# Moving four inverse roots from GpSimd to ScalarE in a gated-attention and expert kernel, with three small edits of its loop

### What is the reference?

```python
def reference(x, ctx, igate_w, igate_b, fgate_w, fgate_b, ln_scale, Wr, br, W1, b1, W2, b2):
    # x, ctx: (8, 256, 256)
    x = x + mlstm(layernorm(x), ctx, ctx)        # per batch, 8 heads of 32
    x = x + experts(layernorm(x))                # 2048 tokens, 8 experts, top 2, capacity 512
    return x

def mlstm(q, k, v):                              # one batch
    ifg = concatenate([q, k, v], axis=-1)
    ig, fg = (ifg @ igate_w.T + igate_b).T, (ifg @ fgate_w.T + fgate_b).T
    cs = cumsum(log_sigmoid(fg), axis=1)
    log_D = where(tril, cs[:, :, None] - cs[:, None, :], -inf) + ig[:, None, :]
    top = max(log_D, axis=-1, keepdims=True)
    C = einsum('hsd,htd->hst', qh, kh) / sqrt(32) * exp(log_D - top)
    n = maximum(abs(C.sum(-1, keepdims=True)), exp(-top))
    h = einsum('hst,htd->hsd', C / (n + 1e-6), vh)
    return layernorm(h, eps=1e-5) * ln_scale

def experts(x):
    logits = x @ Wr + br
    topv, topi = top_k(logits, 2);  gates = softmax(topv)
    # each expert takes its first 512 tokens in order
    h = gelu(xg @ W1 + b1);  out = h @ W2 + b2   # (8, 512, 1024), (8, 512, 256)
    return scatter_add(out * gate)
```

### Which lines change?

The inverse roots of the first normalisation leave GpSimd and become a logarithm and an exponential on ScalarE, placed among its copies: the first ahead of them, the others behind the copies of tiles 3, 6 and 10. VectorE normalises the third group ahead of the statistics of the fourth. The matmuls that hold the clock are fewer in the gate stage (5 instead of 7 and 3) and absent behind the rankings of two late steps (5 each); 5 are new ahead of the loop's first step. In the loop the inverse root of batch 6's second normalisation is taken one step later in ScalarE's order.

```diff
--- before.py
+++ after.py
@@ -350,13 +350,6 @@
             nc.gpsimd.memset(tri[:, :], 1.0)
             nc.gpsimd.memset(stri[:, :], float(E))
 
-            def rstd_x(g):
-                sl = slice(g * LDG, (g + 1) * LDG)
-                pool.wait_ge(x_stats, g + 1)
-                link(nc.gpsimd.tensor_scalar(rs_x[:, sl], mv_x[:, sl, 1], LN_EPS, None, ALU.add))
-                nc.gpsimd.tensor_tensor(rs_x[:, sl], rs_x[:, sl], eps_half[:, 0:LDG], ALU.pow).then_inc(x_rstd, 1)
-
-            rstd_x(0)
             nc.gpsimd.memset(ones_b[:, :], float(E))
             nc.gpsimd.memset(ones[:, :], 1.0)
             nc.gpsimd.memset(last_row[:, :], 0.0)
@@ -364,9 +357,6 @@
             link(nc.gpsimd.memset(pad_row[:, :], 0.0))
             nc.gpsimd.affine_select(out=tri[:, :], in_=tri[:, :], compare_op=ALU.is_ge, fill=0.0,
                                     base=0, pattern=[[1, P]], channel_multiplier=-1)
-            rstd_x(1)
-            rstd_x(2)
-            rstd_x(3)
             nc.gpsimd.affine_select(out=last_row[:, :], in_=last_row[:, :], compare_op=ALU.not_equal, fill=1.0,
                                     base=1 - P, pattern=[[0, P]], channel_multiplier=1)
             nc.gpsimd.affine_select(out=mask[:, :], in_=mask[:, :], compare_op=ALU.is_ge, fill=MASKED,
@@ -524,11 +514,26 @@
                     act.wait_ge(w_in[j], 16)
                     nc.scalar.activation(w_hi[0][:, j, :], w_raw[:, j, :], ACT.Copy).then_inc(w_hi_ready, 1)
 
+            def inverse_root(rs, var):
+
+                link(nc.scalar.activation(rs, var, ACT.Ln, bias=ln_eps[:, 0:1]))
+                return nc.scalar.activation(rs, rs, ACT.Exp, scale=-0.5)
+
+            def rstd_x(g):
+
+                sl = slice(g * LDG, (g + 1) * LDG)
+                act.wait_ge(x_stats, g + 1)
+                inverse_root(rs_x[:, sl], mv_x[:, sl, 1]).then_inc(x_rstd, 1)
+
+            act.wait_ge(consts, 1)
+            rstd_x(0)
             for t in range(NT):
                 act.wait_ge(xc_turned, t + 1)
                 nc.scalar.activation(xcT[:, t, :, :], turn_bank(t), ACT.Copy).then_inc(xc_copied, 1)
                 if t % LDG == 0 and t >= 2 * LDG:
                     gates_copy(t // LDG - 2)
+                if t in (3, 6, 10):
+                    rstd_x((t + 1) // 4 + (t % 4 != 3))
             gates_copy(NG - 2)
             gates_copy(NG - 1)
             diag_queries(0)
@@ -547,13 +552,6 @@
             nc.scalar.activation(kfac[:, :], kfac[:, :], ACT.Exp).then_inc(factors_ready, 1)
             first_high(range(5, PIECES))
 
-            act.wait_ge(consts, 2)
-
-            def inverse_root(rs, mv):
-
-                link(nc.scalar.activation(rs[:, :], mv[:, :, 1], ACT.Ln, bias=ln_eps[:, 0:1]))
-                return nc.scalar.activation(rs[:, :], rs[:, :], ACT.Exp, scale=-0.5)
-
             def pair_exp(b):
 
                 act.wait_ge(topped, b + 1)
@@ -577,10 +575,9 @@
                     nc.scalar.activation(oT_sb[:, :], ps_o[:, :], ACT.Copy).then_inc(oT_copied, 1)
                 if (b := batch_at(step, 6)) is not None and b <= 5:
                     pair_exp(b)
-                if (b := batch_at(step, 3)) == NBATCH - 2:
+                if (b := batch_at(step, 4)) == NBATCH - 2:
                     act.wait_ge(x1_stats, b + 1)
-                    act.wait_ge(row_ready, b)
-                    inverse_root(rs_1, mv_1).then_inc(rs_1_ready, 1)
+                    inverse_root(rs_1[:, :], mv_1[:, :, 1]).then_inc(rs_1_ready, 1)
                 if (b := batch_at(step, 4)) is not None and b < NBATCH - 1:
                     act.wait_ge(x1_rstd, b + 1)
                     if b >= ROWS:
@@ -618,11 +615,11 @@
                     nc.scalar.activation(rowT[:, :, :], ps_r.rearrange("p (k s) -> p k s", k=KC), ACT.Copy).then_inc(rowT_ready, 1)
                 if (b := batch_at(step, 2)) == NBATCH - 1:
                     act.wait_ge(h_stats, b + 1)
-                    inverse_root(rs_h, mv_h).then_inc(h_rstd, 1)
+                    inverse_root(rs_h[:, :], mv_h[:, :, 1]).then_inc(h_rstd, 1)
                 if (b := batch_at(step, 3)) == NBATCH - 1:
                     act.wait_ge(x1_stats, b + 1)
                     act.wait_ge(row_ready, b)
-                    inverse_root(rs_1, mv_1).then_inc(rs_1_ready, 1)
+                    inverse_root(rs_1[:, :], mv_1[:, :, 1]).then_inc(rs_1_ready, 1)
                 if (b := batch_at(step, 5)) is not None and b >= 6:
                     pair_exp(b)
             nc.scalar.preload_act_table_set("gelu_and_others")
@@ -705,8 +702,8 @@
             link(nc.vector.tensor_copy(gw_v[:, :, :], ps_t[:, 4 * w:6 * w].rearrange("p (k n) -> p k n", k=KC)))
             nc.vector.tensor_tensor(gw_all[:, KC:2 * KC, 0:w], ps_t[:, 2 * w:4 * w].rearrange("p (k n) -> p k n", k=KC),
                                     gw_v[:, :, :], ALU.add).then_inc(gw_ready, 1)
+            tokens_normed(2)
             tokens_stats(3)
-            tokens_normed(2)
             tokens_normed(3)
             dve.wait_ge(gates_done, NG)
             dve.wait_ge(small_in, 16 * NSMALL)
@@ -996,9 +993,7 @@
             pe.wait_ge(consts, 1)
             for t in range(NT):
                 if t == LDG:
-                    warm_clock(7, ps_o[:, :])
-                if t == 2 * LDG:
-                    warm_clock(3, ps_o[:, :])
+                    warm_clock(5, ps_o[:, :])
                 turn(t)
                 if t == 5:
                     turn_weights()
@@ -1103,6 +1098,7 @@
                 last.then_inc(o_done, 1)
 
             log_decay(0)
+            keep_clock(5, ps_o[:, :])
             for step in range(STEPS):
                 if 0 <= step - 1 < UNITS:
                     attend(step - 1)
@@ -1128,8 +1124,6 @@
                         keep_clock(13 if b == NBATCH - 2 else 4, ps_s[:, 0:512])
                 if (b := batch_at(step, 6)) is not None:
                     ranks(b)
-                    if UNITS <= step < UNITS + 4:
-                        keep_clock(5, ps_s[:, 0:512])
                 if (b := batch_at(step, 6)) is not None and b + 1 < NBATCH:
                     pe.wait_ge(f_taken, min(b + 3, NBATCH))
                     counts(b)
```

### What did one profiled run look like?

How to read it: one execution, slowest core, us unless ns; L and a number is a source line. 1 busy time by engine, 2 the same in 40 slices (tenths; PEclk the granted TensorE clock), 3 DMA queues, 4 the chain that set the end, 5 groups by cost and what they waited for, 6 DMA issues and landing times.

```text
span 355.8 us, 6816 instructions
## 1 busy us (share of the span) xinstructions
PE 327.5 (92%) x2402; PEld 264.6 (74%) x2402; DVE 225.5 (63%) x540; ACT 197.4 (55%) x391; POOL 201.4 (57%) x273
## 2 busy tenths in 40 slices
PE   8788799899999988989999999999999999999960
PEld 3555376687787754458999999999999999998960
DVE  6863847989999876026664766656757666595320
ACT  1356546585787632137756657566666666666400
POOL 3380802337866645707924865748659557684660
PEclk9999969999999999999999999999999999999995
DMA  6970491002221217385344454544535532000110
GB/s 192 308 238 0 134 337 34 29 31 92 91 75 47 86 52 223 120 266 172 128 162 141 127 180 135 164 150 127 167 128 159 176 118 59 29 17 21 52 67 1
DMA packets 34377, 43.03 MB, mean 121 GB/s; under 512 B 4482, under 2 KB 27728, under 8 KB 34216
## 3 DMA queue, kind: packets, MB, share of 16 engines
q1 hardware_dynamic: 28648, 32.84, 29.0%
q0 software_dynamic: 4608, 9.53, 7.9%
q10 hardware_dynamic: 1088, 0.24, 0.3%
HBM read 30.71 MB, written 14.81 MB: 128 GB/s over the span
## 4 chain that ended last, share of the span: by engine, by line
PE 67%; DVE 13%; POOL 6%; issue 6%; ACT 3%; DMA 1%; SPq 0%; POOLq 0%; DVEq 0%; ACTq 0%
PE ps_s L1196 25%; PE ps_a L1213 11%; PE ps_f L1213 6%; PE ps_o L1213 6%; POOL slots L420 3%; PE ps_s L989 3%; PE ps_o L1067 3%; PE ps_x L1175 2%; PE ps_a L1227 2%; DVE stat_x L674 2%; PE ps_a L1053 1%; PE ps_a L1056 1%; PE ps_f L977 1%; DVE xn L685 1%; PE ps_x L1102 1%
## 5 line engine op out<-in xcount | busy, mean ns | idle before, releaser
L644 ACT ACTIVATE g_f<-ps_s,b_cols 128x512 f32<-128x512 f32 x64 | 44.0, 688 | 61.7 <-PE ps_s L1196 61.5
L912 DVE TENSOR_TENSOR w_lo<-w_raw,w_hi 128x512 fp32r<-128x512 f32 x56 | 42.5, 758 | 55.6 <-ACT w_hi L650 55.5
L474 POOL DMA_INDIRECT acc<-out_dram,token x32 | 36.0, 1127 | 29.1 <-DMA out_dram<-res,token 20.9
L919 DVE TENSOR_TENSOR g_lo<-g_f,g_hi 128x512 fp32r<-128x512 f32 x64 | 48.7, 762 | 4.8 <-ACT g_hi L654 4.8
L1196 PE MATMUL ps_s<-x_hi,w_hi 128*128 128x512 f32 x128 | 51.0, 399 | 0.3 <-DVE x_lo L876 0.3
L484 POOL DMA_INDIRECT out_dram<-res,token x32 | 33.7, 1052 | 30.6 <-DVE res L903 23.7
L1196 PE MATMUL ps_s<-x_lo,w_hi 128*128 128x512 f32 x128 | 50.4, 393 | 0.0
L1196 PE MATMUL ps_s<-x_hi,w_lo 128*128 128x512 f32 x128 | 50.3, 393 | 0.0
L420 POOL DMA_INDIRECT slots<-row,slot_i x32 | 32.7, 1023 | 23.6 <-DVE slot_i L784 13.4
L654 ACT ACTIVATE g_hi<-g_f 128x512 fp32r<-128x512 f32 x64 | 39.8, 622 | 0.3
L650 ACT ACTIVATE w_hi<-w_raw 128x512 fp32r<-128x512 f32 x56 | 34.8, 622 | 0.0
(11 more groups left out here) (230 smaller groups left out, 780.5 us busy)
## 6 DMA issues: line engine op xcount, KB each, us to landing
w_raw<-in_L_ffn_W_dram SPq DMA_DIRECT2D x64, 256.0 KB, 3.0
slots<-pad_row SPq DMA_DIRECT2D x1, 4160.0 KB, 16.2
xg<-slots SPq DMA_DIRECT2D x7, 520.0 KB, 4.6
x_all<-in_x_dram SPq DMA_DIRECT2D x4, 512.0 KB, 9.6
c_all<-in_ctx_dram SPq DMA_DIRECT2D x4, 512.0 KB, 10.0
out_dram<-x_all SPq DMA_DIRECT2D x8, 256.0 KB, 2.3
b_b<-in_L_ffn_b_dram SPq DMA_DIRECT2D x1, 1024.0 KB, 7.3
xg<-slots SPq DMA_DIRECT2D x4, 130.0 KB, 2.4
```

What stands on the lines that cost most here:

```text
L474: nc.gpsimd.indirect_dma_start(acc[:, t, :], None, out_rows, bass.IndirectOffsetOnAxis(ap=token[:, e % 3, t:t + 1], axis=0), bounds_check= ...
L644: nc.scalar.activation(g_f[:, g % 3, :], ps_s[:, (g % 2) * CAP:(g % 2 + 1) * CAP], ACT.Gelu, bias=b1_cols[:, g:g + 1]).then_inc(gelu_done, 1)
L912: nc.vector.tensor_tensor(w_lo[(e + 1) % 2][:, j, :], w_raw[:, j, :], w_hi[(e + 1) % 2][:, j, :].bitcast(F32), ALU.subtract).then_inc(w_lo ...
L919: nc.vector.tensor_tensor(g_lo[:, g % HJ, :], g_f[:, g % 3, :], g_hi[:, g % HJ, :].bitcast(F32), ALU.subtract).then_inc(g_lo_ready, 1)
```

### How fast was the old version?

| | before |
|---|---|
| time, median of 3 runs | 357.84 us (357.68 to 358.18) |
| the profiled execution | 357.51 us, span 355.8 us |
| mean granted TensorE clock | 0.979 |
| TensorE busy | 327.5 us (92%) |
| VectorE busy | 225.5 us (63%) |
| ScalarE busy | 197.4 us (55%) |
| GpSimd busy | 201.4 us (57%) |

### Faster or slower?

New time over old: 0.9866, so faster.

The changed kernel takes 351.84 us (median of 3 runs, 351.24 to 354.37) against 357.84 us before. The medians are 6.0 us apart; the ratio, 0.9866 with a 95% interval of 0.9833 to 0.9899, stands for 4.8 us (3.6 to 6.0), so the change is faster, by less than 2%. Medians and ranges count every run, ratios leave out runs over 1.5% above the fastest of the same kernel. The profiled execution took 351.84 us, its span is 350.1 us.

What follows compares the result with a forecast made beforehand. The kernel was taken as one dependent sequence of gate stage, 21-step loop and unchanged experts, so only the experts' earlier start counts. Terms 1.5 + 2.7 + 1.3 = 5.5 us gave 352.3 us, range 351.2 to 355.4.

Steps and rivals of the forecast that it cites:

- The gate stage: Gate stage ahead of the loop: roots moved to ScalarE and the third group normalised earlier, gains partly overlapping, 1.5 us.
- the swallowed gain: Gate stage: the first handover from GpSimd to ScalarE, about 0.8 us, is probably swallowed by the wait for the context load.
- the price of nothing for the dropped matmuls: Gate stage: the forecast's 1.5 us counts handovers and the third group's order, with no term for clock-holding matmuls removed there.
- The loop's start: Ahead of the loop's first step: five added matmuls fill TensorE's 1.10 us idle stretch; if they hold the clock, 2.7 us.
- half of a low stretch can return: Loop's start: 5.50 us of dense matmul work run at clock 0.50; half of that returns, 2.7 us.
- the forecast's condition: Loop's start: the 2.7 us return only if the five added matmuls hold the clock through TensorE's idle stretch.
- The forecast's other branch: Loop's start: if the clock falls all the same despite the five matmuls, the kernel takes about 355 us.
- The loop's end: Last steps: batch 6's root one step later no longer blocks ScalarE's copy of the last attention output, 1.3 us.
- The ten matmuls dropped: Late loop steps: the ten matmuls stand behind the rankings, and dropping them frees nothing on the path.
- adverse case: Clock falls at loop's start and in last steps, roots block ScalarE's gate-stage copies: all gains eaten, 359 us; slower 0.03.

### Why was the prediction right in its sum and wrong in two of its terms?

The main cause of the gain is that three stretches ahead of the experts became shorter: the gate stage by 2.63 us and the loop's start by 1.36 us in the trace of the measured run, and the way behind the last attention output's copy by 1.40 us. The experts are unchanged at 199.3 us. Together with 0.3 us in the scatters and loads behind the loop and 0.05 us lost in the loop's middle this makes the 5.65 us between the two traces. The forecast was 5.5 us, to 352.3 us, and 351.84 us was measured, 6.0 us under the kernel before. Those are three runs: when the changed kernel was run six more times later, the medians were 3.7 us apart (353.35 against 357.02 us), with a ratio of 0.9874 (0.9829 to 0.992), and the 5.5 us lie within both intervals.

**The gate stage, forecast 1.5 us, measured 2.63 us.** The forecast took 0.8 us for each handover from GpSimd's add and power to ScalarE's logarithm and exponential, let the first one be swallowed by the wait for the context load, and gave the matmuls dropped in this stage no price. Two steps failed.

The first is the swallowed gain. TensorE's first transposition moved from 10.43 to 8.88 us, 1.55 us earlier: the load was not what it waited for. VectorE's first normalisation starts 0.83 us earlier (8.21 instead of 9.04 us), which is the root, and its first operation took 0.50 us instead of 1.29:

```profile
9.04 2.30 DVE L685 TENSOR_SCALAR xn<-x_all,mv_x,rs_x 128x256 f32<-128x256 f32 x4 [1.25 <-POOL rs_x L357]
10.43 0.41 PE L956 MATMUL ps_s<-ident,c_all 128*128 128x128 f32 x2 [1.31 <-issue]
```

All four operations of that normalisation took 2.30 us before and 1.47 after. GpSimd's fills, which now run earlier, may be a part of that: in the one trace with the fills put back beside the normalisation it took 1.84 us, in eight with early fills 1.38 to 1.62. By what way a fill would lengthen it, no run here shows.

The second is the price of nothing for the dropped matmuls. The stage ends 11.5 us after the third group's first transposition in both traces (20.28 to 31.75 us, 17.66 to 29.12 us). Between the first gate product and that transposition the kernel before had three of the matmuls placed to hold the clock, 0.82 us, and a wait of 0.21 us; after the change it has neither, and 1.03 of the 2.63 us are there. The remaining 1.59 us are the gate product's earlier start: it waits for weights that VectorE folds behind the third group's statistics, and with the first two groups normalised earlier these began at 14.26 instead of 15.85 us. With the dropped matmuls put back, these three took 1.46 us on that path and the stage ended at 32.17 us, where in four traces with no further edit in this stage, and with the clock fallen too, it ended at 30.58 to 30.82 us. Dropping the three needed the new order as well: with the fourth group's statistics alone put back ahead of the third group's normalisation, TensorE waited 0.83 us for it, and the stage ended at 31.34 us. What moving the roots to ScalarE is worth by itself stays open, since no run puts the roots back on GpSimd and leaves the rest.

**But the gate stage's gain depends on the execution.** When the changed kernel was profiled again, the clock was granted at 0.76 on average from 15 to 22 us, and the stage ended only 0.93 us earlier than before. Of nine traces with the roots on ScalarE seven show that fall, three of them with a further edit in this stage; the kernel before does not have it in its one trace. Putting the removed matmuls of this stage back did not prevent it: the clock was again 0.76 there. The forecast did not foresee a fall of the clock at this place at all. What lets it fall there was not found.

**The loop's start, forecast 2.7 us, measured 1.36 us.** The fall it starts from is in the trace of before: the clock is 1.00 from 43.4 to 43.9 us, the first part of the idle stretch, and 0.50 from there to 50.7 us. That half of a low stretch can return is an estimate from the 0.50 of the earlier trace rows, and the same trace bears it out: sixteen matmuls of the attention output took 1.98 us at 0.50 and 1.09 us at 1.00.

```profile
47.36 1.98 PE L1067 MATMUL ps_o<-cmat,v_aug 128*64 128x128 f32 x16
...
57.81 1.09 PE L1067 MATMUL ps_o<-cmat,v_aug 128*64 128x128 f32 x16
```

That five matmuls in TensorE's idle stretch hold the clock was the forecast's condition. In the trace of the measured run they did not: the clock had fallen at 40.3 us, before the idle stretch and with TensorE occupied, and the five then took 2.34 us at 0.50 (1.24 us where the clock stayed at 1.00). The low stretch ended sooner, at 43.7 us, so 3.4 us were slow instead of 6.8. In the repeated run no fall came at all, and the interval from the end of the gate stage to the loop's second scores was 16.61 us instead of 19.41: 2.8 us, the full term forecast.

That the five are the cause rests on taking them out. The three traces without them (the kernel before, the change in the gate stage alone, the change without the five) all have 6.8 us of low clock there and 19.05 to 19.61 us for the interval; of the seven with them, five have none, one has 3.4 us and one 6.8 us. Since all five without a low stretch had the fall in the gate stage already, like with like is fewer traces: with that fall, one of six with the five is low there and the one without them; without that fall, 3.4 us with the five and 6.8 us without. The run times point the same way: with the five alone taken out the fastest of ten runs took 353.49 us, and the fastest of the changed kernel's nine 350.46 us, while the kernel before was as fast in both series (355.75 and 355.87 us). So the low stretch is shorter or absent with the five in six of these seven traces, and "hold the clock" was too strong a word. The forecast's other branch, about 355 us if the clock falls all the same, was wrong too: it fell, and the fall cost about half of what it had cost before.

**The two errors cancelled, and that is luck.** 1.5 + 2.7 = 4.2 us was forecast up to the second scores; 2.63 + 1.36 = 3.99 us was measured, and 0.93 + 2.80 = 3.73 us in the repeated profile. The gate term was 1.1 us too small and the loop term 1.3 us too large. In both traces there was one low stretch of 3.4 us to pay for, at one place or the other; without any, the two would come to 2.63 + 2.80 = 5.4 us, an estimate from these two traces.

**The loop's end, forecast 1.3 us, measured 1.40 us.** The forecast said that ScalarE, blocked 4.29 us on batch 6's variance, held up a copy that was ready. Its 126.4 us for "ready" stands in none of the rows it names, but in this one, whose matmuls end at 126.45 us:

```profile
125.36 1.09 PE L1067 MATMUL ps_o<-cmat,v_aug 128*64 128x128 f32 x16 [0.18 <-DVE cmat L853]
```

The change shortened the way from the last scores (the loop's last product of scores and decay) to the third last computation of slots (the places of routed rows) from 6.04 to 4.64 us, and with the root alone moved back it was 6.04 us again. The gain stayed: GpSimd's last scatter begins 5.41 us earlier (142.81 instead of 148.22 us), the first expert matmul 5.65 us.

**The ten matmuls dropped, forecast as freeing nothing on the path.** This held: with them put back the last slots came 0.64 us later (137.81 against 137.12 us), but GpSimd was still busy with scatters and began its last one at 142.91 instead of 142.81 us, and the fastest run was 350.41 us against 350.46. Dropping them may have another price, which the forecast named only in its adverse case: five of the seven traces without them have a low clock that begins between 129 and 135 us, and none of three with them. Where it was low for 6.8 us, the interval between two of the last slot computations grew from 7.78 to 10.42 us. With the ten put back alone the kernel took 351.51 us (350.41 to 352.98) where the change on the same chip took 353.35 us (350.46 to 355.99); the intervals of the two ratios overlap (0.9812 to 0.9863 and 0.9829 to 0.992), so that this is the better kernel is not shown.

### What carries over to other kernels?

Before a stretch of dense matmuls, fill TensorE's idle time, but expect it to shorten or shift the low clock, not to abolish it: here the loop's start was low for 6.8 us in all three traces without the fill and in one of seven with it (one more had 3.4 us), and each of the ten has a low stretch somewhere. Price every fill by its place: three such matmuls between a product and the next transposition took 0.82 us of the path, ten behind the rankings took none. When one engine serves several chains in a fixed order, look for a blocking wait that stands ahead of work already ready: moving one small operation behind it gave 1.4 us here for no work saved. Judge parts of a change between two marks in the trace when the time of whole runs spreads more than the part is worth.

### What did the runs show of the hardware?

The same kernel on one chip took 350.46 us at a mean granted clock of 0.988 and 354.43 us at 0.972 and at 0.980: 4 us without any difference in the program. The kernel before spread over 2.4 us on that chip (355.87 to 358.22). The place of the fall varies as well: it is at 40.3 us in one profiled execution of the changed kernel and at 17.0 us in the other. In windows of 0.2 us all ten traces show a clock of 1.00 or 0.50, apart from the windows in which it changes, and up to 340 us each has at least one stretch at 0.50, of 3.4, 6.8 or 10.2 us.

In the trace of the measured run the clock fell while TensorE was occupied, after an earlier gap: at 40.3 us, 0.7 us into a run of matmuls that followed 0.63 us without work. The idle time that is visible right behind a fall need not be its cause: there it began 0.3 us after the fall.

The matmuls placed to hold the clock are themselves slowed by a fall: during the scatters behind the loop they took 9.67 us at a clock of 1.00 and 11.36 us where it fell to 0.50 at 138.3 us, and the first expert matmul came 0.4 to 0.8 us later (151.64 us against 151.23 and 150.83).
